# A graph network's stage seams: stores and loads in another order, the row of degrees made by GpSimd

**Profile.** One profiled execution on the slowest core, in us unless ns is written; L12 is line 12 of the kernel. 1 busy time (PEld: TensorE's weight loads), 2 busy tenths in 40 slices (PEclk: granted clock), 3 DMA queues, 4 the chain that ended last, 5 costly groups with the idle time before them and its releaser, 6 DMA issues. The chain is left out here.

```text
span 1707.8 us, 30399 instructions
## 1 busy us (share of the span) xinstructions
PE 1484.0 (87%) x11517; PEld 1112.6 (65%) x11517; DVE 1167.0 (68%) x2471; ACT 848.5 (50%) x1748; POOL 1075.2 (63%) x970
## 2 busy tenths in 40 slices
PE   5388888988897899999898999997299999999995
PEld 4266777767675455555555555555188888888884
DVE  7799999999996411111112545545489999999996
ACT  3356666666665200000001222223488888888885
POOL 6378887888882377777737777673255566555650
PEclk9789999999898899999998999998599999999998
DMA  5356767766665989888687999994666676766661
GB/s 159 110 204 214 260 234 244 255 232 211 247 230 190 353 261 287 263 275 265 194 264 217 293 299 282 287 274 118 210 210 202 206 226 216 211 200 200 211 195 44
DMA packets 209448, 386.66 MB, mean 226 GB/s; under 512 B 22117, under 2 KB 179891, under 8 KB 204172
## 3 DMA queue, kind: packets, MB, share of 16 engines
q1 hardware_dynamic: 137280, 258.29, 46.1%
q0 software_dynamic: 39584, 107.06, 20.4%
q10 hardware_dynamic: 32428, 19.24, 3.7%
HBM read 299.21 MB, written 85.29 MB: 225 GB/s over the span
## 5 line engine op out<-in xcount | busy, mean ns | idle before, releaser
L1064 POOL DMA_INDIRECT shared<-rows_hi_lo,edge_pairs x432 | 429.5, 994 | 219.9 <-issue 118.6
L2191 PE MATMUL bank<-weighted,shared 128*128 128x258 f16 x2352 | 394.0, 274 | 0.0
L2191 PE MATMUL wide<-weighted,shared 128*128 128x258 f16 x1274 | 335.2, 274 | 35.0 <-DVE shared L2076 30.3
L2027 POOL DMA_INDIRECT acc<-weighted_rows,edge_pairs x188 | 220.0, 1170 | 205.3 <-issue 104.3
L2240 ACT ACTIVATE att_steps<-feat,steep_src 128x384 bf16<-128x384 f32 (+1 forms) x637 | 326.3, 590 | 37.9 <-DVE shared L2076 37.4
L904 ACT CAST count_stage<-wide 128x784 f16<-128x784 f32 x296 | 238.5, 812 | 149.1 <-PE wide L829 145.0
L868 PE MATMUL bank<-zs,count_stage 128*128 128x256 f16 x1813 | 250.7, 281 | 0.3 <-PE bank L846 0.3
L2191 PEld LDWEIGHTS bank<-weighted,shared 128*128 128x128 f16 x2352 | 229.9, 98 | 30.5
L829 PE MATMUL wide<-shared 128*128 128x196 f16 x1184 | 161.6, 264 | 66.6 <-DVE shared L738 65.3
L868 PEld LDWEIGHTS bank<-zs,count_stage 128*128 128x128 f16 x1813 | 180.1, 100 | 26.1 <-issue 0.5
L1634 PE MATMUL wide<-l_piece,weighted 128*128 128x384 f16 (+1 forms) x1092 | 185.2, 324 | 8.4 <-DMA l_piece<-counts 5.4
(11 more groups left out here) (300 smaller groups left out, 2078.4 us busy)
## 6 DMA issues: line engine op xcount, KB each, us to landing
l_piece<-counts SPq DMA_DIRECT2D x144, 672.0 KB, 5.4
shared<-counts SPq DMA_DIRECT2D x108, 672.0 KB, 4.4
counts<-count_stage SPq DMA_DIRECT2D x37, 1568.0 KB
shared<-rows_hi_lo,edge_pairs POOLq DMA_INDIRECT x552
weighted_rows<-weighted SPq DMA_DIRECT2D x11, 518.0 KB, 8.3
rows_hi_lo<-zs SPq DMA_DIRECT2D x7, 448.0 KB
rows_hi_lo<-weighted SPq DMA_DIRECT2D x7, 448.0 KB
acc<-weighted_rows,edge_pairs POOLq DMA_INDIRECT x188, 3.7
```

The costliest lines, as they stand in the source:

```text
L1064: pool.indirect_dma_start(rows16[:, t, :], None, ztab[k], bass.IndirectOffsetOnAxis(ap=gpairs[:, j, t, 0:1].bitcast(U32), axis=0)).then_in ...
L2027: pool.indirect_dma_start(edge_row(i).bitcast(I32), None, wtab, bass.IndirectOffsetOnAxis(ap=gpairs[:, j, t, 0:1].bitcast(U32), axis=0)).t ...
L2191: mm = nc.tensor.matmul(bank[2 * (d + 1) + kind][:, 0:2 * HE], masks[:, s % NV, kind, d, h, :], wh[:, b, kind * 2 * HE:(kind + 1) * 2 * HE ...
```

**Starting point.**

| what | value |
|---|---|
| median of 3 runs | 1706.32 us (1705.52 to 1709.78) |
| the profiled execution's own time | 1709.55 us |
| its span | 1707.8 us |
| 0 to 549 us (preparation, layer 0): TensorE busy, granted clock | 439.78 us, 0.91 |
| 549 to 1225 us (layers 1 and 2): TensorE busy, granted clock | 588.08 us, 0.93 |
| 1225 to 1708 us (attention): TensorE busy, granted clock | 456.14 us, 0.98 |
| busy over the span: TensorE, VectorE, ScalarE, GpSimd | 87%, 68%, 50%, 63% |
| device memory traffic | 225 GB/s over the span |

**Task.**

```python
def _L0_gnn_ref(x, edge_index, edge_attr, Wm, bm):
    for l in range(n_layer):                       # 3 layers
        m = jnp.concatenate([x[src], x[dst], edge_attr], axis=1)
        m = jnp.einsum('ef,hf->eh', m, Wm[l]) + bm[l]
        x = jax.ops.segment_sum(m, dst, num_segments=n_nodes)
        x = jax.nn.leaky_relu(x, negative_slope=0.01)
    return jax.nn.leaky_relu(x, negative_slope=0.01)

def _L1_gnn_ref(x, edge_index, W, att_src, att_dst, bias):
    h = x @ W
    a_src = h @ att_src
    a_dst = h @ att_dst
    e = jax.nn.leaky_relu(a_src[src] + a_dst[dst], 0.2)
    e_max = jax.ops.segment_max(e, dst, num_segments=n)
    e_exp = jnp.exp(e - e_max[dst])
    denom = jax.ops.segment_sum(e_exp, dst, num_segments=n)
    alpha = e_exp / denom[dst]
    return jax.ops.segment_sum(alpha[:, None] * h[src], dst, num_segments=n) + bias

x = _layernorm(x + _L0_gnn_ref(x, edge_index, edge_attr_32, Wm, bm), axis=-1)
x = _layernorm(x + _L1_gnn_ref(x, edge_index, W, att_src, att_dst, bias), axis=-1)
```

**Modification.** At the start of layer 1, GpSimd copies and stores the row of degrees, which ScalarE did. The seven stores of the row table are split: the sync engine issues four, ScalarE three, directly behind its passes; the sync engine's loads of the second quad's counts stand between its stores. In layer 2, ScalarE issues the loads of x (the last quad's too) ahead of the stores of h, and stores of h and of x1 are counted apart. At the end of layer 2, ScalarE stores the two parts of the row of destination scores. The load of that row past its first three blocks, the stores of the last two quads' weighted rows and the VectorE passes that make their low halves move into the attention's block. There the load of x1 for the first quad comes behind the first steps, and the wait for the last output stores moves into the block behind the attention. Semaphore counts follow; `quad_blocks`, `scaled_rows`, `keep_weighted` and `weigh_low` only move out of the block, the last two with their engine as a parameter.

```diff
@@ -968,9 +968,10 @@
         att_piece = room16[:, 0:n_piece].rearrange("p (c s n) -> p c s n", c=NS, s=ND)
         att_got = [sem(f"att_piece_got{c}") for c in range(NS)]
         across, line_ready, line_out, row_in, rest_in = (sem("a_dst_in_psum"), sem("line_ready"), sem("line_stored"), sem("row_in"),
-                                                         sem("row_rest_in"))
-        guard_step, guard_turned = sem("guard_step"), sem("guard_in_psum")
+                                                         sem("line_end_and_rest_in"))
+        guard_step, guard_turned, h_stored = sem("degrees_and_guard_step"), sem("guard_in_psum"), sem("h_rows_stored")
         line_dram = nc.dram_tensor("a_dst_line", [NB, P], F32).ap()
+        line_all = line_dram.rearrange("(a b) p -> a (b p)", a=1)
         row = feat
         B_END = GQ * NJ - 1
         W_END = NB - B_END
@@ -982,6 +983,41 @@
             a, z = (0 if q else 1), 1 + min(QP - 1, NB - GQ * q)
             return a, z, slice((GQ * q - 1 + a) * P, (GQ * q - 1 + z) * P), slice(a * P, z * P)
+
+        def quad_blocks(q):
+            a, z, _, _ = of_quad(q)
+            return slice(GQ * q - 1 + a, GQ * q - 1 + z)
+
+        def scaled_rows(q, kind):
+
+            _, _, _, w = of_quad(q)
+            if q == NQA - 1:
+                return (x_deg, y_lin)[kind][:, QP * P // 2:QP * P // 2 + w.stop]
+            return (lead, hb)[kind][:, w]
+
+        SP_STORES = 4
+
+        def keep_rows(eng, c, stored):
+
+            eng.wait_ge(lo_ready, c + 1)
+            eng.dma_start(ztab[1][c * PH * P:(c + 1) * PH * P, :].rearrange("(k p) f -> p k f", p=P),
+                          halves[1][:, c * PH:(c + 1) * PH, :, :].rearrange("p k h f -> p k (h f)")).then_inc(stored, 16)
+
+        def weigh_low(dve, q):
+
+            blocks = quad_blocks(q)
+            for kind in range(2):
+                dve.wait_ge(high_ready, 2 * q + kind + 1)
+                nc.vector.tensor_tensor(half(blocks.start, blocks.stop, kind, 1),
+                                        scaled_rows(q, kind).rearrange("p (k f) -> p k f", f=D),
+                                        half(blocks.start, blocks.stop, kind, 0), ALU.subtract).then_inc(low_ready, 1)
+
+        def keep_weighted(sp, q):
+
+            blocks = quad_blocks(q)
+            sp.wait_ge(low_ready, 2 * q + 2)
+            sp.dma_start(wtab[blocks.start * P:blocks.stop * P, :].rearrange("(k p) f -> p k f", p=P),
+                         wh_bits[:, blocks, :]).then_inc(table_out, 16)
         def edges_of(q):
...
@@ -1055,8 +1081,12 @@
                         if l != 1:
                             pool.sem_inc(s_tick, 1)
                         else:
+                            nc.gpsimd.tensor_copy(deg_row, eaT[EA:EA1, :]).then_inc(guard_step, 1)
+                            pool.wait_ge(guard_step, 1)
+                            pool.dma_start(deg16, deg_row).then_inc(deg_ready, 16)
                             for k in (1, 2):
-                                pool.wait_ge(ztab_out, 16 * (2 * PC + (NQA if k == 2 else 0)))
+                                pool.wait_ge(ztab_out, 16 * (PC + SP_STORES + (NQA if k == 2 else 0)))
+                                pool.wait_ge(line_out, 16 * (PC - SP_STORES))
                                 for g, j in enumerate(LG):
                                     n = k * len(LG) + g
                                     for t in range(GT):
@@ -1086,9 +1116,8 @@
                                 nc.scalar.activation(halves[1][:, c * PH:(c + 1) * PH, 0, :],
                                                      acc[:, c * PH * P:(c + 1) * PH * P].rearrange("p (k f) -> p k f", f=D),
                                                      ACT.Copy, scale=unit[:, 2:3]).then_inc(hi_ready, 1)
-                            nc.scalar.copy(deg_row, eaT[EA:EA1, :]).then_inc(scalar_made, 1)
-                            act.wait_ge(scalar_made, 1)
-                            act.dma_start(deg16, deg_row).then_inc(deg_ready, 16)
+                            for c in range(SP_STORES, PC):
+                                keep_rows(act, c, line_out)
                             act.wait_ge(operand_ready, 1)
                             nc.scalar.activation(bnd[:, 3:4], bnd[:, 2:3], ACT.Sqrt, scale=130.0).then_inc(scalar_made, 1)
@@ -1113,13 +1142,15 @@
                                 blocks = quad_blocks(q)
                                 act.wait_ge(hc, 3 * q + 2)
                                 act.dma_start(table_h[blocks.start * P:blocks.stop * P, :].rearrange("(k p) f -> p k f", p=P),
-                                              hrow[:, a:z, :]).then_inc(last_stored, 16)
+                                              hrow[:, a:z, :]).then_inc(h_stored, 16)
                             def keep_line(part):
-                                n = a_lines[part].shape[0]
+                                b, n = part * B_END, a_lines[part].shape[0]
                                 act.wait_ge(across, part + 1)
                                 nc.scalar.copy(a_lines[part], bank[1][0:n, part * P:(part + 1) * P]).then_inc(line_ready, 1)
+                                act.wait_ge(line_ready, part + 1)
+                                act.dma_start(line_dram[b:b + n, :], a_lines[part]).then_inc(rest_in if part else line_out, 16)
                             def take(Q):
@@ -1133,14 +1164,14 @@
                                     act.wait_ge(edges_used, NEP * (edge_count(k, q) + 1))
                                     nc.scalar.activation(sums[v][:, 0:P], bank[7][:, v * P:(v + 1) * P], ACT.Copy, scale=scale_of[k][:, 3:4])
                                 nc.scalar.activation(sums[v][:, d], bank[v][:, d], ACT.Copy, scale=scale_of[k][:, 3:4]).then_inc(taken, 1)
+                                if k == 2:
+                                    if q:
+                                        act.wait_ge(last_stored, 16 * q)
+                                    act.dma_start(resid[:, a:z, :], x[rows, :].rearrange("(k p) f -> p k f", p=P)).then_inc(res_got, 16)
                                 if k == 2 and q == NQA - 1:
                                     keep_h(q - 1)
                                 if k == 2 and q:
                                     exponentials(q - 1)
-                                if k == 2 and q < NQA - 1:
-                                    if q:
-                                        act.wait_ge(last_stored, 32 * q)
-                                    act.dma_start(resid[:, a:z, :], x[rows, :].rearrange("(k p) f -> p k f", p=P)).then_inc(res_got, 16)
                                 act.wait_ge(y_ps, Q + 1)
                                 nc.scalar.copy(feat[:, at], bank[3][:, w]).then_inc(lin, 1)
                                 if k == 1:
@@ -1161,6 +1192,8 @@
                                 nc.scalar.copy(x1t[:, w], bank[5][:, w]).then_inc(x1T, 1)
                                 act.dma_start(x1_dram[rows, :].rearrange("(k p) f -> p k f", p=P), resid[:, a:z, :]).then_inc(last_stored, 16)
                                 act.wait_ge(h_ps, q + 1)
+                                if q:
+                                    act.wait_ge(h_stored, 16 * q)
                                 nc.scalar.copy(hrow[:, a:z, 0:D], bank[6][:, w].rearrange("p (k f) -> p k f", f=D)).then_inc(h_ready, 1)
                                 if q < NQA - 2:
                                     keep_h(q)
@@ -1174,7 +1207,8 @@
                             keep_line(1)
                             high(NQA - 1, 0)
                             high(NQA - 1, 1)
-                            act.wait_ge(last_stored, 32 * NQA)
+                            act.wait_ge(last_stored, 16 * NQA)
+                            act.wait_ge(h_stored, 16 * (NQA - 1))
                     with act.Else():
                         n = act.value_load(turns[0:1, 0:1], min_val=1, max_val=P * NCC // U - 2)
@@ -1212,50 +1246,31 @@
                                 sp.dma_start(ztab[2][blocks.start * P:blocks.stop * P, :].rearrange("(k p) f -> p k f", p=P),
                                              halves[2][:, blocks, :, :].rearrange("p k h f -> p k (h f)")).then_inc(ztab_out, 16)
-                            def keep_weighted(q):
-
-                                blocks = quad_blocks(q)
-                                sp.wait_ge(low_ready, 2 * q + 2)
-                                sp.dma_start(wtab[blocks.start * P:blocks.stop * P, :].rearrange("(k p) f -> p k f", p=P),
-                                             wh_bits[:, blocks, :]).then_inc(table_out, 16)
-
                             for c in range(PC):
                                 read(0, c)
                             for c in range(PC):
-                                sp.wait_ge(lo_ready, c + 1)
-                                sp.dma_start(ztab[1][c * PH * P:(c + 1) * PH * P, :].rearrange("(k p) f -> p k f", p=P),
```

(72 more changed lines are left out.)

**Outcome.** The edit saved 0.85% of the run time.

| | before | after |
|---|---|---|
| median, 7 runs each | 1708.28 us | 1693.32 us (1688.15 to 1698.84) |
| ratio to before | | 0.9915, 95% interval 0.9891 to 0.9938 |
| span of the profiled execution | 1707.8 us | 1686.6 us |
| granted clock over the span | 0.94 | 0.94 |

The account below looks back on a forecast made before the run. The prediction counted TensorE's waits before the attention, at the first seam, in the last layer, and the closing wait: 13 + 1 + 2 + 2 = 18 us, 1706.3 to 1688 us, range 1681 to 1698.

Parts of the forecast that it names:

- The main cause: Gap before the attention: TensorE idles 26.3 us; with the sync engine's chain shortened, the stage ends near 1206.5, 12.3 us less.
- The mechanism: End of layer 2: the second part of the destination scores waits on the sync queue behind the 2.8 MB broadcast until 1218.77.
- Layer 1's seam: Start of layer 1: 5.4 us of waiting for the second quad's counts go, but gathers pace the layer; 1 us counted.
- Layer 2: Last layer: loads of x no longer wait for stores of h; 2 of 4.7 us behind VectorE's chain go.
- The last quad's chain: Before the attention: rows of x asked for earlier shorten this chain, raising the gain there from 12.3 to 13 us.
- the wait for the output store: End of the kernel: this wait, for the store issued at 1699.64, overlaps the closing of the block; 2 us, an estimate.
- A slower outcome: Row table 8 us late through layer 1, broadcast delaying attention's counts and gathers beyond 15 us won; near 1713, slower 0.03.

**Why the prediction was right.**

The forecast was 18 us of gain, 1706.3 to 1688 us; measured were 14.5 us by the ratio (10.6 to 18.6) and a median of 1693.32 us, inside the stated 1681 to 1698.

**The main cause, as forecast.** Ahead of the attention TensorE stood still for 26.3 us, and a chain of small stores and loads on the sync engine ended last: VectorE was done at about 1207 us, the sync engine at 1219. The forecast took 12.3 us off here. The gap in the changed kernel is 13.3 us, 13.0 less, and with the attention's part alone (stores on ScalarE, the large load and the last weighted rows inside the attention) the kernel took 0.9907 of the time before (0.9871 to 0.9943), with the same gap of 13.3 us. That is as much as the whole change brought (0.9915), within the noise. The work moved into the attention cost it nothing: its matmuls take 464.9 us, 464.8 before.

**The mechanism was half right.** The forecast said that the second store of scores, 1 KB that must land before it is read back, was queued behind the 2.8 MB broadcast. It does wait for that load, but leaving its queue does not free it: issued by ScalarE instead, with the rest left alone, it is still awaited for 9.2 us (11.0 on the sync engine), and the gap shrinks by 4.7 us only (ratio 0.9967). There it stood behind 260 KB of ScalarE's stores of x1 and h, and while the load was in flight the 16 DMA engines took the packets of the two queues about one for one, 89 of the load's 22.5 KB and 90 of some 0.5 KB in 5 us. Whether a second queue with nothing else in it would have freed the store is open. With the change complete but for the broadcast, which went back into the old block behind the second store, the next transfer goes 1.2 us after the store, and the gap is 14.9 us. So 11.4 of the 13.0 us come without moving the broadcast out of the block; they come from its order behind the store and, in a part not separated, from the weighted rows and low halves, which stayed in the attention. The move out of the block adds 1.6 us. The Trainium skill, "DMA: Bandwidth & Descriptors", section "Issuing engines are not separate DMA queues", says that transfers started by different engines run on the same 16 DMA engines and interleave. The trace agrees, with its 89 and 90 packets.

**Layer 1's seam: 1 us forecast, none measured.** The forecast kept 1 of the 5.4 us that TensorE waited for counts, because GpSimd's gathers pace that layer. With this part alone the wait for counts fell to 0.3 us and the time did not move (ratio 1.0006, 0.9987 to 1.0025, which leaves room for the 1 us). Of the 5.1 us saved, 1.9 came back as waiting for gathers, 27.5 us instead of 25.6, whose first started 29.4 us into the block instead of 25.6; where the rest went is not shown. Two things happen at the seam. First, the gathers start later, and not because of GpSimd's copy of the degrees: with the degrees made by ScalarE again the first gather stays at 29.6 us. Whether the loads issued between the stores or the split over two queues delays the stores was not separated. Second, GpSimd's copy (5.40 us) lengthens VectorE's passes from 7.53 to 9.24 us, so the first product waits 1.7 us more. The Trainium skill, "SBUF — State Buffer", section "Who interferes with whom", says that a VectorE instruction with two inputs in SBUF contends with a GpSimd instruction that reads SBUF. By that rule VectorE's first pass would be held until the copy ends; the trace agrees, as one of the seven passes takes 2.87 us instead of 1.15, and the first product follows 1.0 us after the copy's end at 557.88.

**Layer 2: 2 us forecast, 2.9 measured on average.** With the loads of x no longer behind the stores of h, the forecast counted a part of the 4.7 us that TensorE waited behind VectorE's chain. The stretch took 7.0 us less in the changed kernel's trace, but averaged over four traces with either order it is 2.9 us. That trace had the higher clock, 0.98 from 875 to 1165 us where the other three with the new order have 0.96. The waits behind VectorE's chain were 4.7, 2.9, 3.0 and 1.5 us with the old order and are not listed with the new one, so all of them went and not 2 us of them. ScalarE's 52.4 us of waiting for the stores of h were nearly all off the path. Alone, this order makes the kernel 0.9943 of before, because it also moves the sync engine's last chain forward (gap 21.4 us); beside the attention's part that gain is not had again, as the gap is 13.3 us with it and without it. The parts' gains, 16, 10 and 0 us, therefore do not add up to the whole. What layer 2's order adds beside the attention's part cannot be told from the times: the whole took 0.9915, the attention's part alone 0.9907.

**The last quad and the end.** The last quad's chain, whose rows of x are asked for earlier, was forecast as 0.7 us shorter and is 1.2 us; the wait for the output store overlaps the block's end and gives the 2 us forecast (8.2 to 6.2 us).

**What is left over.** The terms, with layer 2 at its average, are 13.0 + 1.2 + 2.9 + 2.0 = 19.1 us, above the measured 10.6 to 18.6. The stretch ahead of layer 1, where the instructions are the same, took 549.5 us in the one trace of before, and 551.9 to 556.8 us in the seven traces of changed kernels. With one trace of before this can be chance; it would close the sum, but it was not tried and stays open. A slower outcome, by which late gathers and the load inside the attention eat the gain, did not come: the gathers were 3.8 us late and layer 1 took 315.6 us all the same, 316.8 before.

**What to carry to other kernels.**

Where a stage ends with a small store that something must read back, issue it ahead of the large loads, and not behind other stores on its own queue; another queue alone gave 4.7 of the 13 us here. A wait that vanishes from the pacing engine is only worth what the next limit leaves: count a seam by the engine that paces the stage behind it, here the gathers. Parts that shorten the same chain are timed together as well as alone, since their gains do not add up.

**What the runs showed of the hardware.**

- A 1 KB store is awaited 11.0 us behind a 2.8 MB load on its queue, 9.2 us on another queue behind 260 KB of stores while that load is in flight, and 1.2 us with nothing in flight.
- With two queues at work the DMA engines took 89 packets of 22.5 KB from one and 90 of some 0.5 KB from the other in 5 us; the large ones took 93.1% of the engines' time, the small ones 3.0%.
- A block's end takes 6.3 us from VectorE's last pass to the attention's first instruction, and 1.6 us more with a 2.9 MB load in flight.
- A float32 to float16 copy of one partition, 6272 elements, takes 5.40 us on GpSimd and 5.42 on ScalarE; on GpSimd it held up VectorE's pass over two SBUF inputs (2.87 us instead of 1.15).
